# First attention of a four-layer chain: units of 128 queries instead of 64, with q masked ahead on 32-row tiles, maxima subtracted on TensorE, and fp32 exponentials times fp32 values

### Which function is being tuned?

```python
# _L0_attn_ref: D_MODEL = 128, N_HEADS = 16, D_HEAD = 8, WIN = 32, L = 2048
qkv = (x @ w_qkv).reshape(B, L, 3, N_HEADS, D_HEAD)
q, k, v = (qkv[:, :, 0], qkv[:, :, 1], qkv[:, :, 2])
# blocks of 32 queries; each sees its own block and the one before it
k_kv = jnp.concatenate([jnp.concatenate([zero_blk, kb[:, :, :-1]], axis=2), kb], axis=3)
v_kv = jnp.concatenate([jnp.concatenate([zero_blk, vb[:, :, :-1]], axis=2), vb], axis=3)
scores = jnp.einsum('bhnqd,bhnkd->bhnqk', qb, k_kv) * scale
scores = jnp.where(_band_mask(nb), scores, NEG_INF)
attn = jax.nn.softmax(scores, axis=-1)
ob = jnp.einsum('bhnqk,bhnkd->bhnqd', attn, v_kv)
return out @ w_out
```

### Which lines change?

There are now 16 units (`ND`) of 128 queries. q is no longer stored and masked per unit: once per 512 tokens ScalarE writes the masked high half from PSUM, and VectorE the low half, in four instructions each, one for each head of a group; a group of four heads then is a tile of 32 rows, and scores are products of 32 rows by 128 columns. Maxima are written as bf16 and subtracted by a product with a negative identity in PSUM, and ScalarE exponentiates from PSUM. The exponentials stay fp32: they are transposed, copied once by ScalarE, and multiplied in one fp32 product with fp32 values, which are no longer split. The scores of a unit take half of each of four banks, without a second set. The loop is written out, and no longer a hardware loop. Below are the new lines (`+`) of the main parts; the lines that they replace stand in the functions above.

```diff
+ND = NB // 2
@@ tensor
+            for c in range(4):
+                pe.wait_ge(tr_ev, c + 1)
+                project0(1, c).then_inc(k0, 1)
+            pe.wait_ge(init, 1)
+            for g in range(4):
+                values0(g)
+            for c in range(4):
+                pe.wait_ge(k0_ev, c + 1)
+                project0(0, c).then_inc(q0, 1)
+            for g in range(4, 8):
+                pe.wait_ge(v0_a, g - 3)
+                pe.wait_ge(v0_d, g - 3)
+                values0(g)
+            pe.wait_ge(v0_a, 8)
+            pe.wait_ge(v0_d, 8)
+            def scores0(d):
+                pe.wait_ge(qml, d // 4 + 1)
+                if d:
+                    pe.wait_ge(e0, d)
+                for g in range(G0):
+                    o = ps[:, g, 0:256]
...
+                        nc.tensor.matmul(o, ident_b[:, :], mask0[:, 0, 0:256],
+                                         start=True, stop=False, skip_group_check=True)
+                for i in range(4):
+                    tok = P * d + W0 * i
+                    for q, part in ((qm_hi, 0), (qm_hi, 1), (qm_lo, 0)):
+                        for g in range(G0):
+                            rows = slice(32 * g, 32 * g + 32)
+                            last = nc.tensor.matmul(ps[:, g, 64 * i:64 * i + 64],
+                                                    q[rows, 4 * d + i, :, :].rearrange("p h q -> p (h q)"), kT[rows, part, tok:tok + 2 * W0],
+                                                    start=False, stop=False, skip_group_check=True,
+                                                    tile_position=(32 * g, 0))
+                last.then_inc(s0, 1)
+            def centre0(d):
+                pe.wait_ge(m0, d + 1)
+                for g in range(G0):
+                    last = nc.tensor.matmul(ps[:, g, 0:256], nident_b[:, :], bcast(mxb[:, g, :], 2, 2 * W0),
+                                            start=False, stop=True, skip_group_check=True)
+                last.then_inc(sm0, 1)
+            def turn0(d):
+                pe.wait_ge(e0, d + 1)
+                if d:
+                    pe.wait_ge(cp0, d)
+                else:
+                    pe.wait_ge(qml, 2)
+                for b in range(2):
+                    for g in range(G0):
+                        last = nc.tensor.transpose(ps[:, 4 + b, g * P:(g + 1) * P], exp_s[:, g, P * b:P * b + P],
+                                                   ident[:, :])
+                last.then_inc(t0, 1)
+            def output0(d):
+                pe.wait_ge(cp0, d + 1)
+                if d:
+                    pe.wait_ge(om1_s, d)
+                    pe.wait_ge(ot0, d)
+                    pe.wait_ge(x0, d)
+                else:
+                    pe.wait_ge(qml, 4)
+                for b in range(2):
+                    for g in range(G0):
+                        last = nc.tensor.matmul(ps[:, 6 + b, g * 2 * VW:(g + 1) * 2 * VW],
+                                                pT[:, d % 2, b, g * P:(g + 1) * P],
+                                                V0[:, 2 * d + b, g, :, :].rearrange("p a w -> p (a w)"),
+                                                start=True, stop=True)
+                last.then_inc(pv0, 1)
+            def select0(d):
+                pe.wait_ge(om0, d + 1)
...
+            def project_out0(d):
+                pe.wait_ge(ot0, d + 1)
...
+            for d in range(ND + 3):
+                if d < ND:
+                    scores0(d)
+                if 0 <= d - 1 < ND:
+                    turn0(d - 1)
+                if 0 <= d - 3 < ND:
+                    select0(d - 3)
+                if d < ND:
+                    centre0(d)
+                if 0 <= d - 3 < ND:
+                    project_out0(d - 3)
+                if 0 <= d - 2 < ND:
+                    output0(d - 2)
@@ scalar
+            def masked0(c):
+                act.wait_ge(q0, c + 1)
+                for h in range(HG):
+                    last = nc.scalar.mul(qm_hi[:, 16 * c:16 * c + 16, h, :],
+                                  ps[:, 4 + c, :].rearrange("p (n q) -> p n q", q=W0), hmask[:, h:h + 1])
+                last.then_inc(qmh, 1)
+            for d in range(ND + 3):
+                if 0 <= d - 1 < ND:
+                    act.wait_ge(t0, d)
+                    if d >= 3:
+                        act.wait_ge(pv0, d - 2)
+                    nc.scalar.copy(pT[:, (d - 1) % 2, :, :], ps[:, 4:6, :]).then_inc(cp0, 1)
+                if 0 <= d - 3 < ND:
+                    act.wait_ge(sel0, d - 2)
...
+                    nc.scalar.copy(oT[:, :], ps[:, 6, c0:c0 + P]).then_inc(ot0, 1)
+                if d < ND:
+                    act.wait_ge(sm0, d + 1)
+                    nc.scalar.activation(exp_s[:, :, :], ps[:, 0:4, 0:256], ACT.Exp,
+                                         scale=SC0).then_inc(e0, 1)
+                if d == 0:
+                    masked0(1)
+                if d == 1:
+                    masked0(2)
+                    masked0(3)
@@ vector
+            def masked0(c):
+                ns = slice(16 * c, 16 * c + 16)
+                dve.wait_ge(qmh, c + 1)
+                for h in range(HG):
+                    last = nc.vector.scalar_tensor_tensor(out=qm_lo[:, ns, h, :],
+                                                   in0=ps[:, 4 + c, :].rearrange("p (n q) -> p n q", q=W0),
+                                                   scalar=hmask[:, h:h + 1], in1=qm_hi[:, ns, h, :], op0=ALU.mult,
+                                                   op1=ALU.subtract)
+                last.then_inc(qml, 1)
+            for d in range(ND + 3):
+                if 0 <= d - 3 < ND:
+                    dve.wait_ge(pv0, d - 2)
...
+                    for a in range(2):
+                        last = nc.vector.reciprocal(rc0[:, a, :, :], o[:, a, :, :, VW - 1])
+                    last.then_inc(rc_s, 1)
+                    for a in range(2):
+                        last = nc.vector.tensor_tensor(om1[:, a, :, :].rearrange("p b (g w) -> p b g w", g=G0),
+                                                       o[:, a, :, :, 0:VW - 1],
+                                                       bcast(bcast(gmask[:, :], 1, G0), 1, 2), ALU.mult)
+                    last.then_inc(om1_s, 1)
+                if d < ND:
+                    dve.wait_ge(s0, d + 1)
...
+                    nc.vector.reduce_max(mxb[:, :, :],
+                                         ps[:, 0:4, 0:256].rearrange("p g (n k) -> p g n k", k=2 * W0),
+                                         AX.X).then_inc(m0, 1)
+                if d == 0:
+                    masked0(1)
+                if d == 1:
+                    masked0(2)
+                    masked0(3)
+                if 0 <= d - 3 < ND:
+                    dve.wait_ge(y0, d - 2)
...
+                    nc.vector.tensor_tensor(x[:, d - 3, :], ps[:, 7, c0:c0 + P], x[:, d - 3, :],
+                                            ALU.add).then_inc(x0, 1)
```

More of the change, by code:

```diff
@@ L223, in build @@
         kT = A16[:, 0:2 * (W0 + T)].rearrange("p (a t) -> p a t", a=2)
-        qT = A16[:, 4160:4160 + 2 * T].rearrange("p (a t) -> p a t", a=2)
-        o1 = 8256
         nv = NB * G0 * 2 * VW
[L227 to L244, removed]
+        V0 = arena[:, 2080:2080 + nv].rearrange("p (b g a w) -> p b g a w", b=NB, g=G0, a=2)
+        qm_hi = A16[:, 21056:21056 + HG * T].rearrange("p (n h q) -> p n h q", h=HG, q=W0)
+        om1 = arena[:, 14624:15136].rearrange("p (a b n) -> p a b n", a=2, b=2)
+        om = arena[:, 15136:16160].rearrange("p (r a b n) -> p r a b n", r=2, a=2, b=2)
+        R32 = QA[:, :].rearrange("p a h t -> p (a h t)").bitcast(F32)
+        exp_s = R32[:, 0:1024].rearrange("p (g n) -> p g n", g=G0)
+        pT = R32[:, 1024:3072].rearrange("p (r b n) -> p r b n", r=2, b=2)
+        oT = R32[:, 3072:3200]
+        rc0 = R32[:, 3200:3216].rearrange("p (a b g) -> p a b g", a=2, b=2)
+        mxb = R32[:, 3216:3224].bitcast(BF16).rearrange("p (g n) -> p g n", g=G0)
+        qm_lo = KA[:, :].rearrange("p a h t -> p (a h t)").rearrange("p (n h q) -> p n h q", h=HG, q=W0)
         QBh = QB[:, :, :, :].rearrange("p a h t -> p (a h t)")
@@ L250, in build @@
         ident_b = QBf[:, 512:576].bitcast(BF16)
-        hmask = QBh[:, 1152:1152 + H0 * W0]
+        hmask = QBf[:, 576:576 + HG]
+        nident_b = QBf[:, 580:644].bitcast(BF16)
         gmask = QBf[:, 832:864]
@@ L294, in build @@
         init = sem("init")
[L295 to L298, removed]
+        k0, k0_hi, k0_ev, q0 = (sem(n) for n in ("k0", "k0_hi", "k0_ev", "q0"))
+        v0, v0_a, v0_d = (sem(n) for n in ("v0", "v0_a", "v0_d"))
+        qmh, qml, s0, m0, sm0, e0 = (sem(n) for n in ("qmh", "qml", "s0", "m0", "sm0", "e0"))
+        t0, cp0, pv0, rc_s, om1_s, om0 = (sem(n) for n in ("t0", "cp0", "pv0", "rc_s", "om1_s", "om0"))
         sel0, ot0, y0, x0 = (sem(n) for n in ("sel0", "ot0", "y0", "x0"))
@@ L316, in build @@
```

(210 more changed lines are left out.)

54 lines of the change are left out of this document (3 added, 51 removed).

### What did one profiled run look like?

The page is one execution under the profiler, slowest core; times in us unless marked ns, Lnnn a source line. Parts: engine busy times, 40 slices in busy tenths (PEclk is TensorE's granted clock), DMA queues, the critical chain, the costliest instruction groups (busy, mean ns, idle before and its releaser), DMA issues.

```text
span 1575.2 us, 31832 instructions
## 1 busy us (share of the span) xinstructions
PE 1393.4 (88%) x11944; PEld 599.0 (38%) x11944; DVE 1256.2 (80%) x3199; ACT 739.8 (47%) x1026; POOL 1062.7 (67%) x526
## 2 busy tenths in 40 slices
PE   3577732699999999999999999999999999999956
PEld 2466632233333333333333333333333333333324
DVE  7888877688888888878887888888888888888525
ACT  4322322255545555555455455545555554545513
POOL 5466520047787778777777887788778877888850
PEclk9677876589999999999999999999999999999978
DMA  3000010000000000000000000000000000000000
GB/s 102 2 0 0 0 54 0 1 1 8 8 8 17 8 9 8 16 9 8 8 17 8 9 8 17 9 15 12 13 8 8 17 8 8 8 8 8 11 20 27
DMA packets 37527, 20.04 MB, mean 13 GB/s; under 512 B 27280, under 2 KB 32400, under 8 KB 37264
## 3 DMA queue, kind: packets, MB, share of 16 engines
q1 hardware_dynamic: 37392, 18.21, 4.6%
HBM read 16.89 MB, written 1.18 MB: 11 GB/s over the span
## 4 chain that ended last, share of the span: by engine, by line
PE 68%; DVE 10%; ACT 3%; POOL 3%; issue 3%; POOLq 0%; DVEq 0%
PE ps L676 24%; PE ps L565 8%; PE ps L658 6%; PE ps L652 6%; PE ps L655 6%; PE ps L635 5%; POOL accP L1283 3%; DVE junk L1093 3%; PE ps L581 2%; PE ps L603 2%; PE ps L610 2%; DVE arena L1141 2%; PE ps L590 2%; PE ps L664 2%; ACT big L865 1%
## 5 line engine op out<-in xcount | busy, mean ns | idle before, releaser
L1283 POOL TENSOR_TENSOR accP<-accP,big 128x1024 f32<-128x1024 f32 x320 | 754.7, 2358 | 96.0 <-ACT big L865 60.1
L1093 DVE CUSTOM_DVE_ANT_0 junk<-ps,dist 128x512 f16<-128x512 f32 x1024 | 664.7, 687 | 172.3 <-PE ps L565 172.0
L865 ACT ACTIVATE big<-ps 128x1024 f32<-128x1024 f32 x512 | 496.5, 1021 | 531.2 <-PE ps L658 386.5
L676 PE MATMUL ps<-big,arena 128*64 128x512 f32 x1024 | 485.1, 596 | 0.0
L678 PE MATMUL ps<-big,arena 128*64 128x512 f32 x1024 | 485.1, 596 | 0.0
L1141 DVE TENSOR_REDUCE arena<-big 128x64 f32<-128x256 f32 x512 | 278.0, 596 | 9.2 <-POOL accP L1272 9.2
L1279 POOL TENSOR_TENSOR accP<-big 128x1024 f32<-128x1024 f32 x32 | 75.5, 2360 | 258.8 <-ACT big L865 258.8
L565 PE MATMUL ps<-arena 64*128 64x512 f16 x1024 | 201.6, 389 | 24.5 <-DVE mx L1093 23.0
L676 PEld LDWEIGHTS ps<-big,arena 128*64 128x64 f32 x1024 | 130.7, 137 | 214.4 <-issue 157.1
L652 PE MATMUL ps<-arena 64*128 64x512 f16 x1024 | 194.9, 377 | 0.0
L658 PE MATMUL ps<-arena 64*128 64x512 f16 x1024 | 194.8, 377 | 0.0
(11 more groups left out here) (171 smaller groups left out, 1728.2 us busy)
## 6 DMA issues: line engine op xcount, KB each, us to landing
rec_b<-rec_row SPq DMA_DIRECT2D x62, 128.0 KB, 2.9
BK<-in_bk SPq DMA_DIRECT2D x32, 52.0 KB
big<-in_w SPq DMA_DIRECT2D x1, 1536.0 KB, 7.3
diag<-in_diag SPq DMA_DIRECT2D x8, 128.0 KB
out<-x SPq DMA_DIRECT2D x4, 256.0 KB, 2.3
dist<-in_dist SPq DMA_DIRECT2D x1, 992.0 KB, 5.2
den_c<-den_sb SPq DMA_DIRECT2D x62, 2.0 KB, 2.0
rec_row<-rec_c SPq DMA_DIRECT2D x62, 2.0 KB, 1.5
```

The lines of the kernel that those rows point to most:

```text
L676: nc.tensor.matmul(PV[0:64, :], V1[:, a, J, 0:64], PS[:, place(s), 0, :], start=J == 0, stop=J == NT - 1)
L865: nc.scalar.activation(PS[:, place(s), :, :], ps[:, b:b + 2, :], ACT.Exp).then_inc(exp_done, 1)
L1093: nc.vector.tensor_tensor_reduce(out=junk[:, g % MXB, :], in0=ps[:, 5 + g % MXB, :], in1=dist[:, c0:c0 + 512], scale=1.0, scalar=-3.0e38, ...
L1283: nc.gpsimd.tensor_tensor(accP[:, u % 2, :, :], accP[:, u % 2, :, :], PS[:, place(s), :, :], ALU.add).then_inc(sum_pool, 1)
```

### What were the times without the change?

| what | before |
|---|---|
| median of three runs | 1574.65 us |
| the profiled execution, its time | 1576.98 us |
| its span in the profile | 1575.2 us |
| busy: TensorE, VectorE, ScalarE, GpSimd | 1393.4, 1256.2, 739.8, 1062.7 us |
| first reduction of maxima in the first attention starts | 48.22 us |
| last addition to x in the first attention starts | 202.37 us |
| granted TensorE clock, slices of 39.4 us, first six of 40 | 9, 6, 7, 7, 8, 7 tenths |

### Faster or slower?

Change in run time: -1.4%.

The changed kernel takes 1553.06 us (median of four runs, 1549.92 to 1559.88) against 1575.82 us before: a ratio of 0.9862, 95% interval 0.9842 to 0.9881. The forecast was 1545 us, between 1526 and 1564. The profiled execution took 1549.92 us, with a span of 1548.1 us, 27.1 us less than before.

The account below looks back on a forecast made before the run. TensorE was to bound the loop at 7.1 us per 128 queries, 114 us for sixteen units; with first maxima at 42, 10 us of stalls and 8 of draining, the stage ends near 174, a 29 us gain: 1545 us, 1526 to 1564.

Parts of the forecast that it names:

- way to slower: In the loop: TensorE stays at its lower clock, row tiles don't overlap, unit 10.2 us, kernel 1595 us; slower given 0.06.
- The bound after the change: In the first attention's loop: the bound moves from VectorE to TensorE, in a cycle without a second set of score banks.
- The sum: TensorE's work for 128 queries, from transposes to the wait behind the projection, added up to 7.1 us.
- the wait behind the projection: End of a unit: output projection and TensorE's wait for VectorE's addition behind it, together 0.8 us.
- Eight value products: TensorE in each unit: eight fp32 value products take 1.5 us at the clock of the rows.
- four regroupings: TensorE in each unit: four selections, as the prediction called them, take 0.75 us.
- the eight transposes: TensorE in each unit: eight transposes take 1.8 us at the clock of the rows.
- the 48 scores: TensorE in each unit: 48 score products take 2.2 us, or 0.8 if four row tiles run side by side.
- Drain: End of the stage, behind the sixteen units: draining takes 8 us.
- values without a low half: Ahead of the loop: values without a low half let first maxima start some 6 us earlier, at 42.
- a stall: First two units: late masking of three quarters of q stalls them by about 10 us.

Follow-up runs that it names:

- the run with a busy drain: Changed kernel with twelve extra TensorE products of 256 columns ahead of each regrouping in the last three turns: median 1544.26 us, ratio 0.9829.
- its three variants: Kernel before with VectorE's masks left out (1524.23 us), with GpSimd's masks left out (1537.22 us), or with extra products keeping TensorE busy (1571.05 us).
- its two other variants: Changed kernel with score products issued row tile by row tile (1614.00 us), or with extra TensorE products in the drain (1544.26 us).

### Why was the prediction right, and by which errors?

**The main cause of the outcome.** The kernel before was bound in this stage by VectorE's turn, above all by the masks of q, and the change takes them out of the loop. With VectorE's masks alone left out the old kernel took 1524.2 us where 1575.8 was its time; with GpSimd's masks alone left out it took 1537.2 us, mostly since VectorE's own masks fell from 930 to 417 ns. In the changed kernel a unit of 128 queries, of which there are 16, takes 6.56 us in the regular part, where they took 9.57. From the first maxima to the last, the old loop took 145.3 us; at 6.56 us throughout the new one would take 47 less. The first units and one slow unit give back 9.7 of that and the drain 20.8, and the stage starts 11.2 us earlier: 27.7 us for the stage. The median of the kernel fell by 22.8 us, mostly since two of four runs were slower than the profiled one. What the move of the subtraction to TensorE and the written-out loop did by themselves was not tried.

**Clock.** The granted clock rose from about 0.76 to 1.00 in the regular part, and one could think that this was the gain. With extra products that kept TensorE busy in the old kernel the clock rose to 1.00 as well, and the kernel took 1571.1 us, 4.8 less. In the old kernel the low clock was a consequence of the wait for VectorE. In the new one a high clock is a condition: with the score products issued tile by tile the clock stayed at 0.50, a unit took 11.73 us and the kernel 1614.0 us. The prediction's way to slower (row tiles that don't overlap, TensorE at its lower level, 10.2 us a unit, 1595 us) is thus real, dearer than it was priced, and hangs on the order of the 48 score products.

**The bound after the change was half right.** The prediction summed TensorE's work to 7.1 us for a unit. The unit is 6.56 us and TensorE is busy 89% of the time, but what closes it is a ring through four engines: value product 1.97 us, reciprocals and cut 0.9, scaling on GpSimd 1.05, regrouping 1.08, copy 0.27, projection 0.49, addition 0.29, plus handovers. With the drain's clock held up by extra products, a turn without scores or transposes still took 6.54 us, so a shorter sum on TensorE would not have shortened it. The sum named the wait behind the projection and missed that everything from one value product to the next is serial.

**Terms mis-sized.** Eight value products were put at 1.5 us at the old stretch's clock, and four regroupings at 0.75, from the mean per instruction; but an fp32 product shows as two instructions, and they took 1.97 and 1.08 us even at the full clock. The sum came out near all the same because the clock was higher than assumed: the eight transposes took 1.06 us and not 1.8 (1.97 at 0.50), and the 48 scores 0.55 and not 0.8 (0.83 at 0.50).

**Drain.** It was put at 8 us behind the last unit, which makes 15 from the last maxima, and took 29.9. Three value products are still to come there, the ring doesn't let them overlap, and at 1.2 GHz a turn is 9.37 us. With the clock held up for most of it the drain took 24.9 us: of the 15 us that the forecast missed, at least 5 go with the clock (the last turn still ran at the lower level), and most of the rest goes with three turns of the ring, one after another, of 6.54 us each even at the full clock.

**Start and stalls.** The first maxima came at 37.0 us and not at 42. Of the 11.2 us gained there, 4.5 belong to the first norm and not to the change of plan: VectorE's second instruction, starting at 9.6 us, took 5.73 us before and 1.26 after. The other 6.7 are near the 6 that were forecast for values without a low half. With the fp16 halves put back the first maxima came 9.4 us later, at 46.4; 4.5 of that were again this instruction, and the other 4.9 are mostly the values. Masking three quarters of q only beside the first units made the first three take 27.4 us instead of 19.6, a stall of 8 where 10 was forecast.

**Sum.** Forecast: 42 + (10 + 15 x 7.1) + 15 = 174 us. Measured: 37.0 + 108.1 + 29.9 = 175.0. A start 5 us earlier and a loop 8 us shorter than forecast paid for a drain that was 15 us longer. That the sum came within 1.5 us is luck; that the loop got faster because masking left VectorE's turn is not. The median lies 8 us above the forecast. Three of these come from two of four runs that were 6 and 10 us longer than the profiled one, at a granted clock of 0.934 instead of 0.941 over the span. The other 5 are in the profiled run as well: the old kernel's profiled run was 2.3 us above the median from which the forecast was counted, and the gain between the profiled runs was 27.1 us where 29 was forecast.

**What the change left.** With the fp16 halves of exponentials and values put back and all else of the change kept, the kernel took 1535.0 us, 18 less than the changed one: the unit fell to 5.47 and the drain to 22.8 us. VectorE, no longer the bound, had time for splitting, while the fp32 product lengthened the ring.

### What carries over to other kernels?

When the busiest engine loses its work, look for the next ring before summing the next engine: follow one PSUM bank from its write through every reader back to its next write, and count the fill and the drain at the lower clock. An elementwise instruction with two SBUF inputs on VectorE should be priced with GpSimd running beside it, as it will be. Work moved from VectorE to TensorE to relieve VectorE can be too much: here splitting for fp16 was cheaper than an fp32 product, once VectorE had room.

### What had not been expected of the hardware

- An engine that is idle over a third of the time can be part of the bound: without GpSimd's masks VectorE's took 417 ns instead of 930 in the same stretch, and 38.6 us went.
- The order of products on row tiles set TensorE's clock for the whole stage: 0.50 over 129 us in which TensorE was busy 96%, against 1.00 with the same products going round the four tiles (busy 89% of 65 us). The cause is open.
- In the changed kernel the clock fell to 0.50 near 141 us, in the middle of units that had repeated to within 0.01 us for 60 us, and was back at 1.00 near 147.5; that unit took 8.49 us. TensorE had done nothing else before it than in the units ahead, and its longest wait there was 0.48 us. In the run with a busy drain one earlier unit was as long (8.57 us), so it isn't tied to a place in the program; the cause is open.
- The second instruction of VectorE, 16 numbers wide, took 5.7 us in the kernel before, in its three variants and in the changed kernel with fp16 halves, and 1.3 to 1.4 us in the changed kernel and its two other variants. It goes with the build; what causes it wasn't tried.
